# Sparse attention: one negation of the maxima for four heads, and 16 mask columns moved from VectorE to GpSimd

### What does this kernel compute?

```python
scores = jnp.einsum('bhqd,bhkd->bhqk', q, k) / np.sqrt(hd)          # sparse: 16 heads of 16
vals, idx = jax.lax.top_k(scores, 16)
sparse = zeros_like(scores).at[rows, idx].set(vals)                 # the others stay 0, not -inf
attn = jax.nn.softmax(sparse, axis=-1)
out = jnp.einsum('bhqk,bhkd->bhqd', attn, v)
...
scores = jnp.einsum('bhsd,btd->bhst', Q, Kc) * scale                # dense: 4 heads of 64
attn = jax.nn.softmax(scores, axis=-1)
out = jnp.einsum('bhst,btd->bhsd', attn, Vc)
```

### What was edited?

VectorE no longer negates the maximum of each sparse unit between match_replace and second max. A new step, once in a group, in the tick of the group's fourth sparse unit and ahead of that unit's match_replace, negates the maxima of all four in one instruction over four strided columns. The negated maxima get two sets of buffers, one for each of two successive groups, and ScalarE waits for a new semaphore ahead of the exponential of a group's first unit. The boundary of the mask goes from column 240 to column 224.

```diff
--- before.py
+++ after.py
@@ -468,7 +468,7 @@
         WIDE = P // GROUP
         SLOTS = 2 * PARTS
         KQ = SLOTS * HD0
-        R, RT = 5, 10
+        R, RT = BLKU, 10
         Q_PART = (0, 0, 1, 1, 0, 2)
         K_PART = (0, 1, 0, 1, 2, 0)
         q = s.sb("q", [KQ, HEADS0, SEQ], BF16)
@@ -482,7 +482,7 @@
         w = s.sb("w", [P, R, SEQ])
         wT = s.sb("wT", [P, RT, SEQ])
         m8 = s.sb("m8", [P, R, TOPK])
-        negm = s.sb("negm", [P, R])
+        negm = s.sb("negm", [P, 2, BLKU])
         sums = s.sb("sums", [P, 2, TU])
         rsum = s.sb("rsum", [P, 2, TU])
         oT = s.sb("oT", [P, 2, BANK])
@@ -497,6 +497,7 @@
         scored = s.sem("scored")
         copied = s.sem("copied")
         thr_ok = s.sem("thr_ok")
+        neg_ok = s.sem("neg_ok")
         dmask = s.sem("dmask")
         pmask = s.sem("pmask")
         exped = s.sem("exped")
@@ -511,7 +512,7 @@
         dve = s.sem("dve")
         passed = s.sem("passed")
         pad = s.sem("pad")
-        CUT = 240
+        CUT = 224
         b = s.block()
 
         def dense(k):
@@ -527,6 +528,9 @@
 
         def unit(bi, r, k):
             return (bi * ROUNDS + r) * U + k
+
+        def group(bi, r, k):
+            return (bi * ROUNDS + r) * (U // BLKU) + k // BLKU
 
         def tile(bi, r, k):
             return (bi * ROUNDS + r) * 2 + k // TU
@@ -688,8 +692,10 @@
                     e.wait_ge(turned, 2 * n + 2)
                 if u % TU == 0:
                     e.wait_ge(o_ok, tile(bi, r, u) + 1)
+                if u % BLKU == 0:
+                    e.wait_ge(neg_ok, group(bi, r, u) + 1)
                 e.activation(w[:, u % R, :], (sb if dense(u) else w)[:, u % R, :], ACT.Exp,
-                             bias=negm[:, u % R:u % R + 1],
+                             bias=negm[:, u // BLKU % 2, u % BLKU:u % BLKU + 1],
                              accum_out=sums[:, u // TU, u % TU:u % TU + 1]).then_inc(exped, 1)
 
             def copy_turned(bi, r, u, phase):
@@ -741,7 +747,8 @@
                 e.wait_ge(turned, 2 * n + 2)
                 e.wait_ge(thr_ok, n + 1)
                 if dense(u):
-                    e.tensor_scalar(negm[:, z:z + 1], m8[:, z, 0:1], -1.0, None, ALU.mult).then_inc(dmask, 1)
+                    e.tensor_scalar(negm[:, u // BLKU % 2, GROUP:BLKU], m8[:, z, 0:1], -1.0, None,
+                                    ALU.mult).then_inc(dmask, 1)
                 else:
                     e.scalar_tensor_tensor(w[:, z, 0:CUT], sb[:, z, 0:CUT], m8[:, z, TOPK - 1:TOPK],
                                            sb[:, z, 0:CUT], ALU.is_ge, ALU.mult).then_inc(dmask, 1)
@@ -754,10 +761,17 @@
                 e.sem_inc(passed, 1)
                 e.match_replace(cut[:], m8[:, z, 0:8], sb[:, z, :], NEG).then_inc(dve, 1)
 
-                e.tensor_scalar(negm[:, z:z + 1], m8[:, z, 0:1], 0.0, -1.0, ALU.max, ALU.mult)
                 e.wait_ge(dve, 2 * sn + 2)
                 e.sem_inc(passed, 1)
                 e.max(m8[:, z, 8:16], cut[:]).then_inc(thr_ok, 1)
+
+            def negate(bi, r, u, phase):
+                if u % BLKU != GROUP - 1:
+                    return
+                e.wait_ge(dve, 2 * sparse_no(bi, r, u) + 1)
+                e.sem_inc(passed, 1)
+                e.tensor_scalar(negm[:, u // BLKU % 2, 0:GROUP], m8[:, 0:GROUP, 0], 0.0, -1.0, ALU.max,
+                                ALU.mult).then_inc(neg_ok, 1)
 
             def divide(bi, r, u, phase):
                 if u % TU != TU - 1:
@@ -780,7 +794,7 @@
                     e.wait_ge(pT_free[j], pT_uses(bi, r, u, phase) + 2)
                 e.sem_inc(o_ok, 1)
 
-            long_ticks(e, BATCH, ROUNDS, U, [(0, largest), (1, mask), (9, divide), (0, next_largest)])
+            long_ticks(e, BATCH, ROUNDS, U, [(0, largest), (1, mask), (9, divide), (0, negate), (0, next_largest)])
 
         @b.gpsimd
         def _(e):
```

### Where does the old version spend its time?

One profiled execution on the slowest core, in us unless ns is written; L12 is line 12 of the kernel. 1 busy time (PEld: TensorE's weight loads), 2 busy tenths in 40 slices (PEclk: granted clock), 3 DMA queues, 4 the chain that ended last, 5 costly groups with the idle time before them and its releaser, 6 DMA issues. The chain is left out here.

```text
span 4023.9 us, 81163 instructions
## 1 busy us (share of the span) xinstructions
PE 3123.9 (78%) x22888; PEld 2134.6 (53%) x22889; DVE 2950.9 (73%) x5120; ACT 2426.0 (60%) x4263; POOL 2473.9 (61%) x1402
## 2 busy tenths in 40 slices
PE   6848778888787887878887888757599785099899
PEld 3525445555455554555555555546477553088666
DVE  3449999999999999999999999933433354266444
ACT  2328888888888888888888888823344311122211
POOL 3239989888988898888898988860420141600131
PEclk9967988888888889897888888867799887599999
DMA  5470000130000220000310000053332254622242
GB/s 210 167 138 5 6 9 7 24 71 7 6 9 6 40 56 6 9 7 6 56 40 9 6 6 9 5 165 105 122 112 83 84 186 159 224 70 71 98 146 83
DMA packets 214608, 264.45 MB, mean 66 GB/s; under 512 B 29972, under 2 KB 176660, under 8 KB 213972
## 3 DMA queue, kind: packets, MB, share of 16 engines
q1 hardware_dynamic: 172116, 180.45, 16.2%
q0 software_dynamic: 18048, 54.28, 3.9%
q10 hardware_dynamic: 24064, 25.17, 1.9%
HBM read 144.48 MB, written 115.34 MB: 65 GB/s over the span
## 5 line engine op out<-in xcount | busy, mean ns | idle before, releaser
L799 POOL TENSOR_SCALAR at_w<-at_sb,at_m 128x784 f32<-128x784 f32 x512 | 1148.2, 2243 | 246.1 <-DVE at_m L760 231.3
L618 PE MATMUL at_pT<-ident,at_w 128*128 128x128 f32 x5120 | 845.4, 317 | 324.7 <-ACT at_wT L701 293.1
L618 PEld LDWEIGHTS at_pT<-ident,at_w 128*128 128x128 f32 x5120 | 671.5, 162 | 735.8 <-ACT at_wT L701 511.3
L802 POOL TENSOR_TENSOR at_w<-at_w,at_sb 128x784 f32<-128x784 f32 x512 | 950.0, 1855 | 42.7
L681 ACT ACTIVATE at_sb<-at_pS 128x1024 f32<-128x1024 f32 x640 | 668.6, 1045 | 348.4 <-PE at_pS L606 203.5
L701 ACT ACTIVATE at_wT<-at_pT 128x512 f32<-128x512 f32 x1280 | 704.6, 616 | 6.4 <-PE at_pT L618 6.2
L760 DVE MAX8 at_m<-at_cut 128x8 f32<-128x1024 f32 x512 | 628.8, 1228 | 43.7
L737 DVE MAX8 at_m<-at_sb 128x8 f32<-128x1024 f32 x512 | 620.0, 1211 | 47.5 <-ACT at_sb L681 31.5
L691 ACT ACTIVATE at_w<-at_w,at_negm 128x1024 f32<-128x1024 f32 x512 | 595.8, 1164 | 57.2 <-POOL at_w L802 53.6
L755 DVE MATCH_REPLACE8 at_cut<-at_m,at_sb 128x1024 f32<-128x1024 f32 x512 | 618.2, 1207 | 1.9 <-issue 1.8
L608 PE MATMUL at_pS<-at_k,at_q 96*128 96x512 bf16 x1024 | 348.1, 425 | 64.6 <-issue 35.7
(11 more groups left out here) (212 smaller groups left out, 3961.7 us busy)
## 6 DMA issues: line engine op xcount, KB each, us to landing
e_xb<-scr_xs SPq DMA_DIRECT2D x208, 128.0 KB, 2.1
scr_ys<-e_yb SPq DMA_DIRECT2D x176, 128.0 KB, 1.7
at_q<-scr_qP SPq DMA_DIRECT2D x96, 128.0 KB, 4.9
at_k<-scr_kP SPq DMA_DIRECT2D x96, 128.0 KB, 7.3
scr_xs<-pj_zero POOLq DMA_DIRECT2D x18, 512.0 KB, 13.0
scr_o<-at_o ACTq DMA_DIRECT2D x64, 128.0 KB, 1.8
rt_o<-scr_o SPq DMA_DIRECT2D x16, 512.0 KB, 6.8
e_raw<-in_e_w ACTq DMA_DIRECT2D x16, 512.0 KB, 6.5
```

The source lines that it names most:

```text
L618: m = e.transpose(pT[:, j, (c % 4) * P:(c % 4 + 1) * P], w[:, u % R, c * P:(c + 1) * P], ident[:])
L799: e.tensor_scalar(w[:, z, CUT:], sb[:, z, CUT:], m8[:, z, TOPK - 1:TOPK], None, ALU.is_ge).then_inc(pmask, 1)
L802: e.tensor_tensor(w[:, z, CUT:], w[:, z, CUT:], sb[:, z, CUT:], ALU.mult).then_inc(pmask, 1)
```

### How fast was the old version?

| | before |
|---|---|
| time, median of 3 runs | 4033.77 us (4030.18 to 4035.52) |
| the profiled execution's own time | 4025.69 us |
| its span in the profile | 4023.9 us |
| VectorE busy over the span | 2950.9 us (73%) |
| TensorE busy over the span | 3123.9 us (78%) |
| ScalarE busy over the span | 2426.0 us (60%) |
| GpSimd busy over the span | 2473.9 us (61%) |
| second max of a sparse unit, L760 | 512 of 1228 ns |
| VectorE's mask of 240 columns, L746 | 512 of 488 ns |
| GpSimd's mask of 784 columns, L799 and L802 | 512 of 2243 ns and 512 of 1855 ns |
| negation of a sparse maximum, L757 | 512 of 142 ns |

### What was expected?

The prediction took VectorE to set the time in the attention stage. To 4034 us it added 29 us for new negations and took off 9 us for mask columns and 5 us for removed negations: 4048 us, range 4012 to 4060 us.

### Did it help?

The kernel now needs 2.2% more time.

| | before | after |
|---|---|---|
| time, median | 4031.97 us (6 runs) | 4121.72 us (6 runs, 4117.79 to 4126.27) |
| ratio of after to before | | 1.0225, 95% interval 1.0212 to 1.0238 |
| the profiled execution's own time, and its span | 4025.69 us, 4023.9 us | 4120.29 us, 4118.5 us |

The change costs 90 us, 2.2%. The forecast was 4048 us, with a range up to 4060 us.

What follows compares the result with a forecast made beforehand.

Steps and rivals of the forecast that it cites:

- the late exponential: ScalarE, a group's first exponential: waits for the fourth unit's maximum, but ScalarE has idle time to catch up; nothing added.
- the mask boundary: VectorE's mask: 16 columns moved to GpSimd take 17 ns off each of 512 masks, 9 us less.
- The added negation: VectorE, between mask and match_replace, once per group: nothing hides it, 128 x 0.23 = 29 us more.
- the price is what VectorE loses: Attention stage: VectorE sets the time, so its order of work per group gives the price, 15 us more in sum.
- the one-column negations between match_replace and second max: VectorE: they sit where second max waits anyhow; each of 512 removals gains about 0.01 us, 5 us in all.
- The prediction's way to the faster side: Ahead of second max: negation and increment make 0.10 of 0.15 us; removals gain 51 us, 4003 us; chance of faster 0.23.

### Why was the prediction wrong?

The forecast was 4048 us, 15 us of cost from VectorE's own order of work (4034 + 15 is 4049); the kernel took 4121.7 us, 90 us more than before. Three terms were wrong: the late exponential, put at nothing and worth 65 us; the hold of the new negation, not thought of and worth 52 us where the first is absent; and the mask boundary, put at a gain of 9 us and in fact a loss of 24 us. With the late exponential present, the hold adds almost nothing.

**The main cause: the exponentials start later, and ScalarE does not catch up.** The prediction said that the first exponential of a group now waits for the fourth unit's maximum, but that ScalarE has the idle time to catch up, and added nothing. This is the step that failed. Averaged over the traces, the first exponential of a tile starts 14.1 us behind the tile's first max instead of 11.0 us. From there to the copy of the tile's eleventh unit it is 24.4 us before the change and 24.2 us after: a chain of ScalarE's own work, TensorE's turning back of the finished tile, and a wait for dense scores (4.99 us in the tile looked at), with 0.2 us of slack in it. (Between the kernels without and with the dependence, told below, the exponential moves by 3.5 us and the copy by 2.7 us.) At that copy VectorE had 0.6 us in hand (the copy ended at 36.4 us, VectorE started at 37.0 us), and the copy now comes 3.0 us later. VectorE then starts 0.2 us behind the copy's end, which leaves 0.4 us of the 0.6 us to use up, so it loses about 2.6 us in each tile; 2.58 us were measured. Of ScalarE's 348 us of idle time ahead of its copies in the kernel before, 308 us were waits for TensorE's scores, which stand inside such chains; read as a share of a 500 us window, they looked like time to spare. TensorE's clock does not make the difference: the dense scores behind the turning back took 3.54 us on average before and 3.65 us after. Shown by experiment: with the four-column negation ahead of the tile's division, so that no negation is held, the kernel took 4119.6 us with the dependence and 4054.2 us without it, 65 us for the dependence alone, and the waits of VectorE for ScalarE's copies differed by 63 us.

**A second cost lies in parallel with it, and without the first would have cost nearly as much.** Behind a division the four-column negation starts beside GpSimd's TENSOR_TENSOR and is held until that ends, 31 times of 128, 1.70 us instead of 0.16 us. It costs 52 us where ScalarE is in time (4105.9 us against 4054.2 us) and nothing clear of the noise where it is late (4121.7 us against 4119.6 us, while the kernel before ran 4 us slower beside the first than beside the second), since VectorE has to wait then anyhow. The two do not add: 65 and 52 us alone, 63 to 67 us together. Taking away only the hold gives back at most 2 us, only the dependence 12 to 16 us; only without both does the kernel come down to 4054.2 us. That the hold belongs to the four-column form is shown by a kernel with four one-column negations in the same place: none of its 512 was longer than 0.155 us. The prediction had no term for the hold, and took the price of a negation with one column for that of one with four.

The Trainium skill's page "SBUF — State Buffer", section "Who interferes with whom", states that VectorE and GpSimd share a port pair under an exclusive lock that is held for a whole instruction, that a `tensor_scalar` can run in a mode that takes it, and that the loser waits until the end. The trace agrees for GpSimd's TENSOR_TENSOR: the negation ended at 1522.04 us and GpSimd's instruction at 1522.01 us, and all 31 held ones ended 0.03 us behind it. It does not agree for GpSimd's TENSOR_SCALAR: 97 of the 128 negations in the changed kernel, and all 128 with the negation ahead of the division, started while one was running and took 0.16 us.

**Moving 16 columns of the mask was a loss, not a gain.** The prediction took 17 ns off each of 512 masks, 9 us. With the boundary moved alone the kernel took 4051.8 us against 4027.9 us: 24 us more. GpSimd's two passes together grow by 0.08 us, so GpSimd starts later behind VectorE's second max within a group, and 274 of VectorE's 512 masks start only 0.5 or 0.6 us behind the start of GpSimd's first pass, where it had been 142. Started that early a mask is slower: 0.63 us at 0.5 us, 0.43 us at 0.8 us. Its mean went from 488 to 541 ns for 16 columns fewer, which is 27 us over 512 masks. The prediction saw that GpSimd has idle time, which is true, and did not ask what GpSimd's place in time does to VectorE.

**The added negation was overpriced.** It was put at 0.23 us each, 29 us, from the dense unit's negation in the same place. It holds the next instruction for 0.07 us in the trace, which over 128 of them would be 9 us (an estimate: its price was not measured by itself). The run that has it but neither the dependence nor the hold was 2 us above the run with the mask boundary alone, with masks 14 us shorter and other waits 9 us longer. The 0.23 us was misread: the match_replace behind the dense negation depends on a first max ahead of it, and that wait is as long with the negation between as without (1.37 us from the max's start to the load in both), so the 0.23 us belong to the wait.

**Right:** that the price is what VectorE loses, and that the one-column negations between match_replace and second max were free. The distance from one to the other is 1.353 us with none between and 1.354 us with one, over 512 each, so a change that takes them out has nothing to win. The prediction's way to the faster side rested on that gap, and there was none.

What stays open: 24 us for the mask boundary, 2 us for the negation and 65 us for the dependence are 91 us, but they are the steps of one row of kernels that ends at the kernel with the negation ahead of the division, so their sum must come out and proves nothing. How the parts share the 90 us depends on the order in which they are taken. The dependence was priced only with the boundary at column 224, where part of the mask's loss is hidden: with the boundary alone VectorE reaches a tile's eleventh unit 0.5 us later than before, and in the changed kernel it has to wait for ScalarE there in any case. The kernel with the boundary at column 240 and everything else of the change was not run.

### What carries over to other kernels?

An engine with idle time in a window is not an engine that can start later: follow the chain from the delayed instruction to the next thing that the bounding engine needs, and compare the delay with the slack at that point, here 0.6 us against 3.0 us. The negations in the shadow of a semaphore wait cost nothing here, so gathering four of them into one had nothing to win, and added the dependence on the last of the four. Where VectorE and GpSimd work side by side, price a moved piece by where it puts the two engines' instructions against each other, not by its columns.

### What did the runs show of the hardware?

- A VectorE tensor_scalar of four columns took 0.16 us beside GpSimd's TENSOR_SCALAR (2.28 us long) and up to 1.81 us beside its TENSOR_TENSOR, ending with it. One of a single column took 0.14 us beside either.
- VectorE's scalar_tensor_tensor, with both tensors in SBUF, took 0.43 us for 224 columns when it started 0.8 us behind the start of GpSimd's TENSOR_SCALAR, and 0.63 us when it started 0.5 us behind it. Started 0.5 to 0.7 us behind, it ended 1.17 us behind GpSimd's start on average.
- TensorE is mostly in its low clock where a finished tile is turned back: in the changed kernel the granted clock over the 5.5 us from that point was 0.50 to 0.66 in each of the 32 tiles. In the tile shown, TensorE was busy for 1.14 of the 3.5 us ahead, with a granted clock of 0.89 and a wait of 2.63 us for ScalarE, and then had 0.50 (1.2 GHz) from 1516.5 to 1522.5 us. The dense scores took 3.78 us there; in the same kernel they took 1.98 us at the high clock (1.00, 2.4 GHz). Columns are stretch, length, busy us (count) of PE, PEld, DVE, ACT, POOL; clock; DMA:

```profile
1513.00:1516.50 3.50, 1.14 (x8) 0.84 (x8) 3.35 (x6) 3.50 (x8) 3.42 (x3) 0.89 0.69 219
1516.50:1522.50 6.00, 5.38 (x11) 2.51 (x12) 5.61 (x9) 1.06 (x3) 5.42 (x3) 0.50 0.33 92
```
